# Q's and K's biases first in DVE's fifth woven f-iteration, spaced weight transfers, and V's projection a quarter later

## The chip, the cores and the metric

The kernel runs on one core of a Trainium2 chip. The metric is device time in microseconds from start to end of one launch; lower is better. Five engines work at once from instruction streams of their own and wait for each other by semaphores: TensorE (PE, matmuls), VectorE (DVE), ScalarE (ACT), GpSimd (POOL) and SyncE (SP, which here issues all ordinary DMAs, in order). An instruction that waits holds up all that stands behind it on its engine.

## The reference

The inputs are 64 blocks of 128 tokens of width 256, with a context of the same shape. Cut to what matters:

```python
def reference(x, ctx, g_xattn, g_ffn, ...):
    # cross-attention: 16 heads of 16, biases on q, k, v and the output, rope on q and k
    q = rope(layernorm(x) @ Wq.T + bq); k = rope(ctx @ Wk.T + bk); v = ctx @ Wv.T + bv
    out = softmax(q @ k.T * 16**-0.5) @ v
    x = x + tanh(g_xattn) * (out @ Wo.T + bo)
    # experts: each of 16 takes its 64 best tokens of each block
    h = layernorm(x)
    probs = softmax_over_experts(silu(h @ router_w1) @ router_w2)
    weights, idx = top_k(probs.transpose, 64); weights = weights / (sum(weights) + 1e-9)
    y = (silu(h[idx] @ w1) * (h[idx] @ w2)) @ w3
    return x + tanh(g_ffn) * scatter_add(idx, y * weights)
```

## The kernel before

Everything is written by hand in one order for each engine. Every matrix product is done as three fp16 products of a high and a low half (`three_pass`), so a value that PE has made is copied by ACT (the high half) and again by DVE (what is left, the low half) before PE reads it.

The program has two stretches. In the first, `for t in range(FIRST, START)` with t from -5 to 15, attention runs alone: iteration t works on several blocks at once, each at another step, and is written as four quarters. In the quarters PE takes the scores of four heads (`scores`), turns the probabilities (`turn_p`), weighs V by them (`weigh_v`), and between these the projections of later blocks: `project_qk(t + 3)`, `project_v(t + 2)` and, for x and the context, transposes (`turn_x(t + 3)`). ACT's copy of these transposes, `x_high(t + 3)`, stands on ACT between the exponentials `exps(t, 0)` and `exps(t, 1)`.

In the second, woven stretch, `for u in range(UNITS)` with `for f in range(FC)`, PE runs the experts: u counts 128 pairs of an expert and a group of 8 blocks, f the four quarters of the hidden width. Attention for later blocks is woven in: one iteration t takes two u, so eight f-iterations, numbered s from 0 to 7. "The fifth" is s = 4.

The names that the change touches:

- `bias_qk` (DVE, tile `qk`) reads the bank that `project_qk` filled on PE at s = 3, adds the biases and writes `qk`. It first waits for `s_rot_sin`: POOL must have read the previous block's `qk`, which `rotate_sin` (tile `rot_b`) does at s = 3 of the same iteration.
- `weighted` (DVE, tile `Y`) takes the result of `down` out of its bank and scales it. PE's `select`, after `up_gate` at s = 4, waits for it by `s_y_sb`; then `slots_of` (DVE) waits for `select`.
- `route_2` (PE, tile `aT`, 16 columns) stands behind `up_value` at s = 4 and writes into the bank that `bias_qk` empties, so `m_free` makes it wait for `s_qk_sb`.
- `p_low` (DVE) makes low halves of the probabilities, from t = 24 on in the tile named `w_raw` at line 1337; earlier, and with attention alone, in `PT`.
- `keep_split` writes an expert's split weights back to memory (`w_split`, 512 KB, line 394), `load` brings the next raw ones (`w_raw`, 512 KB, line 389). `turn_h`, `turn_att` and `turn_qk` are transposing DMAs; PE's `route_1` waits for `hT` of `turn_h`.
- `v_high` (ACT) and `v_low` (DVE) empty V's bank after `project_v`, and `project_v` of a block waits for `v_low` of the block before it.
- `split_weights` is a chain of five instructions on POOL, once for each group of 8 blocks.

Of the kernel before, what the change touches and what calls it, by code (L numbers as in the profile page):

```python
# [27 lines left out]
START = 16  # L28
# [21 lines left out]
def flamingo_kernel(nc, io):  # L50
# [14 lines left out]
    with ctx:  # L65
# [310 lines left out]
        def _(sp):  # L376
# [11 lines left out]
            def load(m, e):  # L388
                sp.dma_start(raw[m][:, :, :], src[m][e]).then_inc(w_in[m], 16)
# [59 lines left out]
            def load_x(n):  # L449
                if has(n):  # L450
                    need(sp, s_xn_ready, n - 1)
                    sp.wait_ge(s_x_in_done, 16 * n)
                    sp.dma_start(x_in[:, n % 2, :], io["x"][n]).then_inc(s_x_in_done, 16)

            def turn_qk(n):
                if has(n):
                    sp.wait_ge(s_qk_lo, n + 1)
                    need(sp, s_scores, 4 * (n - 1))
                    need(sp, s_qT_in, 16 * n)
                    for e in range(2):  # L460
                        need(sp, s_kT_in[e], 16 * n)
                    sp.dma_start_transpose(QT[:, n % 2, :, :], QS[:, :, :, :].rearrange("p h s d -> p (h s d)")
                                           ).then_inc(s_qT_in, 16)
                    for e in range(2):
                        sp.dma_start_transpose(KT[:, n % 2, e, :, :], K_wide[:, e, :]).then_inc(s_kT_in[e], 16)
# [10 lines left out]
            for t in range(FIRST, START):  # L476
                if t == FIRST + 2:
                    for i, b in enumerate((io["bv"], io["bo"])):
                        sp.dma_start(bvo[:, i, :], b.partition_broadcast(P)).then_inc(s_small_in, 16)
                    for i, g in enumerate((io["g_xattn"], io["g_ffn"])):  # L480
                        sp.dma_start(gates[:, i:i + 1], g.partition_broadcast(P)).then_inc(s_small_in, 16)
                    sp.dma_start(rw1_raw[:, :, :], io["rw1"].rearrange("(c p) h -> p c h", p=P)).then_inc(s_small_in, 16)
                    sp.dma_start(rw2_raw[:, :], io["rw2"]).then_inc(s_small_in, 16)
                    sp.dma_start(iota[:, :], io["iota"]).then_inc(s_small_in, 16)
                    sp.dma_start(rows_in[:, :, :], io["rows"].rearrange("p (n c) -> p n c", c=3)).then_inc(s_small_in, 16)
                    for m in range(3):
                        load(m, 0)
                load_ctx(t + 4)
                turn_h(t - 3)
                load_res(t - 1)  # L490
                store(t - 2)
                turn_att(t - 1)
                load_x(t + 6)
                turn_qk(t + 2)
                if t == 2:
                    for m in range(2):
                        keep_split(m, 0)
                        load(m, 1)

            for u in range(0, UNITS, 2):  # L500
                t = START + u // 2
# [226 lines left out]
        def _(pe):  # L728
# [242 lines left out]
            for t in range(FIRST, START):  # L971
                turn_p(t - 1, 3)
                scores(t, 1)
                weigh_v(t - 1, 2)
                turn_x(t + 3)
                if t == 12:
                    turn_logits(0, t)

                turn_p(t, 0)
                scores(t, 2)  # L980
                weigh_v(t - 1, 3)
                project_out(t - 2)

                turn_p(t, 1)
                scores(t, 3)
                project_qk(t + 3)
                weigh_v(t, 0)
                route_2(t - 4)

                turn_p(t, 2)  # L990
                scores(t + 1, 0)
                weigh_v(t, 1)
                route_1(t - 3)
                project_v(t + 2)
                if t == FIRST + 2:
                    pe.wait_ge(s_small_in, SMALL_IN)
                    for k in range(K):
                        mm = pe.transpose(banks[4][:, k * P:(k + 1) * P], bvo[:, 0, k * P:(k + 1) * P], ident[:, :])
                    mm.then_inc(s_bvT_ps, 1)
                    pe.wait_ge(s_bvT_lo, 1)  # L1000
                    three_pass(pe, banks[5][:, 0:D], lambda a, k: bvT[:, a, k, :],
                               lambda b, k: WT4[:, 3, b, k, :], range(K)).then_inc(s_bias_ps, 1)
                    pe.wait_ge(s_rw_lo, 2)
                    pe.wait_ge(s_bias_sb, 1)
# [311 lines left out]
        def _(dve):  # L1316
# [218 lines left out]
            for t in range(FIRST, START):  # L1535
                chosen = FIRST_PIECES[t] if t in FIRST_PIECES else [()] * 4
                p_low(t - 1, 2)
                for piece in chosen[0]:
                    routing(0, piece)
                route_gate(t - 4)  # L1540
                if t > FIRST:
                    x_stats(t + 5)
                minima(t, 1)
                if t > FIRST:
                    x_moments(t + 5)

                p_low(t - 1, 3)
                x_low(t + 3)
                for piece in chosen[1]:
                    routing(0, piece)  # L1550
                minima(t, 2)

                divide(t - 1)
                p_low(t, 0)
                att_out(t - 1)
                add_att(t - 2)
                for piece in chosen[2]:
                    routing(0, piece)
                minima(t, 3)
                h_stats(t - 2)  # L1560

                p_low(t, 1)
                bias_qk(t + 3)
                h_moments(t - 2)
                logits(t - 4)
                v_low(t + 1)
                for piece in chosen[3]:
                    routing(0, piece)
                minima(t + 1, 0)
                norm_h(t - 2)  # L1570
                if t == FIRST + 2:
                    dve.wait_ge(s_rw_hi, 2)
                    low(rw1[:, LO, :, :], rw1_raw[:, :, :], rw1[:, HI, :, :], W_UP).then_inc(s_rw_lo, 1)
                    low(rw2[:, LO, :], rw2_raw[:, :], rw2[:, HI, :], W_UP).then_inc(s_rw_lo, 1)
                    dve.wait_ge(s_tanh_done, 1)
                    dve.tensor_scalar(x_scale[:, :], tanh_g[:, 0:1], 1.0 / (W_UP * ATT_UP), None,
                                      ALU.mult).then_inc(s_scales_set, 1)
                    dve.tensor_scalar(w_scale[:, :], tanh_g[:, 1:2], 1.0 / W_UP, None,
                                      ALU.mult).then_inc(s_scales_set, 1)
                    dve.wait_ge(s_bvT_hi, 1)  # L1580
                    low(bvT[:, LO, :, :], banks[4][:, 0:D].rearrange("p (k q) -> p k q", k=K), bvT[:, HI, :, :],
                        ATT_UP).then_inc(s_bvT_lo, 1)
                    dve.wait_ge(s_bias_ps, 1)
                    dve.scalar_tensor_tensor(out=bias[:, :], in0=banks[5][:, 0:D], scalar=1.0 / (W_UP * ATT_UP),
                                             in1=bvo[:, 1, :], op0=ALU.mult, op1=ALU.add).then_inc(s_bias_sb, 1)
                    dve.wait_ge(s_bias_hi, 1)
                    low(bias_lo[:, :], bias[:, :], bias_hi[:, :], W_UP).then_inc(s_bias_lo, 1)
                    dve.wait_ge(s_bias_lo, 1)
                    dve.tensor_scalar(bias_row0[:, :], bias_hi[:, :], ident[:, 0:1], None,
                                      ALU.mult).then_inc(s_bias_half, 1)  # L1590
                    dve.wait_ge(s_bias_half, 1)
                    dve.scalar_tensor_tensor(out=bias_row[:, :], in0=bias_lo[:, :], scalar=ident[:, 1:2],
                                             in1=bias_row0[:, :], op0=ALU.mult, op1=ALU.add).then_inc(s_bias_set, 1)
                    dve.wait_ge(s_scales_set, 2)
                    dve.wait_ge(s_small_in, SMALL_IN)
                    for m in range(2):
                        weights(m, 0)
# [5 lines left out]
            for u in range(UNITS):  # L1603
                q, i, t = u // QE, u % QE, START + u // 2
                for f in range(FC):
                    s = 4 * (u % 2) + f
                    g, k = routed(t)
                    if previous(u, f)[0] >= 1:
                        weighted(previous(u, f)[0] - 1, previous(u, f)[1])
                    if s == 0:  # L1610
# [16 lines left out]
                    if s == (4 if by_dma(t - 1) else 3):  # L1627
                        divide(t - 1)
                        att_out(t - 1)
                    if s == 4:  # L1630
                        bias_qk(t + 3)
                    if s == 5:
                        logits(t - 4)
                        h_moments(t - 2)
# [88 lines left out]
```

## Time and profile before

| what | value |
|---|---|
| median of 3 runs | 2703.8 us (2700.0 to 2704.06) |
| the profiled execution's own time | 2705.82 us |
| its span, first to last instruction | 2704.0 us |
| PE busy | 2591.5 us, 96% of the span |
| DVE, ACT, POOL busy | 1886.5, 1577.3, 2081.3 us |
| PE busy, 0 to 235 us | 169.17 us |
| PE busy, 235 to 2690 us | 2420.21 us of 2455 |

The span is what the profile covers; 1.8 us lie around it. Busy time is the time in which an engine ran an instruction of its own, without waits. The first 235 us are about the stretch with attention alone.

### The profile page before, as it was taken

How to read it: one execution, taken by the hardware profiler on the slowest of the kernel's cores; microseconds unless marked ns; L12 is line 12 of the kernel's file. 1: busy time of each engine (PE TensorE's matmuls, PEld its weight loads, DVE VectorE, ACT ScalarE, POOL GpSimd, SP SyncE). 2: the span in 40 equal slices, each digit the busy share in tenths (PEclk: the TensorE clock that was granted, in tenths of full speed). 3: DMA queues.
4: the chain of work that ended last, by engine and by line, in shares of the span. 5: the costliest groups of instructions: out<-in, count | busy, mean ns of one | idle time of the engine just before them, and what ended most of it. 6: DMA issues, size and time to landing. Idle time of an engine off the chain costs nothing. (4 is left out here: it accounts for less than half of the span.)

```text
span 2704.0 us, 61282 instructions
## 1 busy us (share of the span) xinstructions
PE 2591.5 (96%) x20784; PEld 1729.1 (64%) x20784; DVE 1886.5 (70%) x3629; ACT 1577.3 (58%) x3610; POOL 2081.3 (77%) x1994
## 2 busy tenths in 40 slices
PE   6788999999999999999999999999999999999997
PEld 5675666666666666666666666666666666666664
DVE  5787888877777777777777777777777655555443
ACT  5787676665665565565565556556556544444442
POOL 5776888877878887887888788788788776676666
PEclk9888999999999999999999999999999999999999
DMA  5766888878878878787877887888888755555554
GB/s 139 160 135 154 218 208 208 217 152 179 179 156 188 169 162 183 167 175 170 175 173 164 189 171 160 183 167 169 174 165 182 167 137 127 125 125 127 125 125 90
DMA packets 627636, 442.21 MB, mean 164 GB/s; under 512 B 461440, under 2 KB 569984, under 8 KB 627328
## 3 DMA queue, kind: packets, MB, share of 16 engines
q1 hardware_dynamic: 553600, 371.15, 53.7%
q0 software_dynamic: 73728, 67.14, 20.9%
q8 instruction: 171, 2.80, 0.4%
q14 instruction: 137, 1.12, 0.1%
HBM read 228.43 MB, written 100.66 MB: 122 GB/s over the span
## 5 line engine op out<-in xcount | busy, mean ns | idle before, releaser
L45 PE MATMUL bank<-X,W 128*128 128x512 f16 x6144 | 1455.1, 379 | 1.5 <-ACT X L1093 1.5
L675 POOL DMA_INDIRECT out_dram<-Y,slot_row x512 | 822.4, 1606 | 177.0 <-issue 88.8
L45 PEld LDWEIGHTS bank<-X,W 128*128 128x128 f16 x6144 | 583.2, 98 | 544.0 <-issue 1.9
L664 POOL TENSOR_TENSOR U<-sg,U 128x512 f16<-128x512 f32 x512 | 650.3, 1270 | 344.1 <-ACT U L1093 341.8
L45 PE MATMUL bank<-W,U 128*128 128x256 f16 x6144 | 754.0, 272 | 3.3 <-DVE Y L1503 1.7
L45 PEld LDWEIGHTS bank<-W,U 128*128 128x128 f16 x6144 | 589.6, 98 | 99.4 <-DVE Y L1503 2.6
L1518 DVE SCALAR_TENSOR_TENSOR sg<-sg,bank 128x512 f32<-128x512 f32 x512 | 351.3, 686 | 414.7 <-ACT sg L1216 413.1
L1093 ACT ACTIVATE U<-sg 128x512 f16<-128x512 f32 x512 | 322.7, 630 | 532.3 <-DVE sg L1525 528.7
L1216 ACT ACTIVATE sg<-bank 128x512 f32<-128x512 f32 x512 | 305.7, 597 | 321.0 <-PE bank L45 317.9
L1503 DVE TENSOR_SCALAR Y<-bank,slots 128x256 f32<-128x256 f32 x512 | 245.9, 480 | 241.6 <-PE bank L45 240.0
L1093 ACT ACTIVATE X<-bank 128x512 f16<-128x512 f32 (+1 forms) x513 | 302.7, 596 | 186.5 <-PE bank L925 177.7
L1525 DVE SCALAR_TENSOR_TENSOR sg<-bank,sg 128x512 f32<-128x512 f32 x512 | 349.8, 683 | 19.3 <-DVE sg L1518 0.5
L1121 ACT ACTIVATE Pr<-bank,mn 128x128 f32<-128x128 f32 x1024 | 291.5, 374 | 13.6 <-DVE mn L1331 13.4
L925 PE MATMUL bank<-pick,H 128*128 128x256 f16 x1024 | 196.0, 275 | 1.8 <-DVE pick L1492 1.4
L45 PE MATMUL bank<-WT,xT 128*128 128x256 f16 x1152 | 152.7, 280 | 26.4 <-DVE V L1318 15.1
L1331 DVE TENSOR_REDUCE mn<-bank 128x4 f32<-128x512 f32 x256 | 174.4, 681 | 4.3 <-PE bank L784 4.1
L1492 DVE TENSOR_TENSOR pick<-POS,iota 128x512 f16<-128x512 f16 x128 | 169.0, 1322 | 0.0
L1337 DVE TENSOR_TENSOR w_raw<-Pr,w_raw 128x512 f16<-128x512 f32 x160 | 168.2, 1051 | 0.0
L45 PEld LDWEIGHTS bank<-V,PT 128*128 128x128 f16 x3072 | 112.5, 97 | 62.9 <-DVE PT L1342 20.1
L45 PEld LDWEIGHTS bank<-WT,xT 128*128 128x128 f16 x1152 | 109.3, 100 | 55.0 <-DVE V L1318 17.3
L45 PE MATMUL bank<-V,PT 128*128 128x17 f16 x3072 | 116.4, 171 | 13.7 <-DVE PT L1342 13.1
L602 POOL TENSOR_TENSOR rot_b<-qk,rope 128x256 f32<-128x256 f32 x128 | 117.8, 1155 | 0.0
(125 smaller groups left out, 2620.8 us busy)
## 6 DMA issues: line engine op xcount, KB each, us to landing
W<-w_split SPq DMA_DIRECT2D x336, 512.0 KB, 6.1
w_raw<-in_w_dram SPq DMA_DIRECT2D x48, 512.0 KB, 5.1
w_split<-W SPq DMA_DIRECT2D x48, 512.0 KB, 3.6
x_in<-in_x_dram SPq DMA_DIRECT2D x64, 128.0 KB, 3.3
c_in<-in_ctx_dram SPq DMA_DIRECT2D x64, 128.0 KB
x_res<-in_x_dram SPq DMA_DIRECT2D x64, 128.0 KB
out_dram<-x SPq DMA_DIRECT2D x64, 128.0 KB, 2.7
out_dram<-Y,slot_row POOLq DMA_INDIRECT x512, 3.9
```

What stands on the lines that cost most here:

```text
L45: mm = eng.matmul(out, stationary(a, k), moving(b, k), start=(first and n == 0), stop=(last and n == len(todo) - 1), skip_group_check=True)
L664: pool.tensor_tensor(U[:, u % 2, LO, f, :], sg[:, f % 2, :], U[:, u % 2, HI, f, :], ALU.subtract).then_inc(s_u_lo, 1)
L675: pool.indirect_dma_start(out=out_rows, out_offset=bass.IndirectOffsetOnAxis(ap=slot_row[:, u % 2, t:t + 1], axis=0), in_=Y[:, t, :], in_o ...
L925: mm = pe.matmul(dst[:, 256 * k:256 * (k + 1)], H[:, n % RING, half, k * P:(k + 1) * P], pick[:, q % 2, b // 2, :, b % 2, :], start=True, ...
L1093: return act.activation(out, in_, ACT.Copy, scale=scale)
L1121: a = act.activation(Pr[:, c % 2, h, :], S_bank(n, c)[:, h * P:(h + 1) * P], ACT.Exp, bias=mn[:, c % 2, h:h + 1], scale=-1.0)
L1216: act.activation(sg[:, f % 2, :], G_ps[:, :], ACT.Tanh, scale=0.5 / W_UP).then_inc(s_th_done, 1)
L1331: dve.tensor_reduce(mn[:, c % 2, :], S_bank(n, c)[:, :].rearrange("p (h k) -> p h k", h=4), AX_X, ALU.min).then_inc(s_min_done, 1)
L1492: dve.tensor_tensor(pick[:, q % 2, b2, :, :, :], pos.rearrange("p b i -> p i b").unsqueeze(3).broadcast_to([P, QE, 2, TOP]), iota[:, :].un ...
L1503: dve.tensor_scalar(Y[:, t, :], Y_ps[:, 0:D], slots[:, u % 2, t, 0:1], None, ALU.mult).then_inc(s_y_sb, 1)
L1518: dve.scalar_tensor_tensor(out=sg[:, f % 2, :], in0=sg[:, f % 2, :], scalar=1.0, in1=G_ps[:, :], op0=ALU.add, op1=ALU.mult).then_inc(s_gat ...
L1525: dve.scalar_tensor_tensor(out=sg[:, f % 2, :], in0=V_ps[:, :], scalar=0.5 / (W_UP * W_UP), in1=sg[:, f % 2, :], op0=ALU.mult, op1=ALU.mul ...
```

## The change

Three edits. On DVE, `bias_qk(t + 3)` moves to the head of the f-iteration with s = 4. With attention alone, four weight transfers that were issued together at t = 2, behind `turn_qk`, are issued one each at t = 2, 4, 6 and 8, ahead of `turn_qk`. Also there, `project_v` moves on PE from the end of an iteration to the first quarter of the next, ahead of `turn_x`, and `v_low` on DVE from the fourth quarter to the first quarter of the next; ACT's `v_high` stays. The last iteration (t = 15) does both places, so that the woven stretch finds what it found.

```diff
@@ block.sync, attention alone
                 load_x(t + 6)
+                if t in (2, 6):
+                    keep_split(t // 4, 0)
+                if t in (4, 8):
+                    load(t // 4 - 1, 1)
                 turn_qk(t + 2)
-                if t == 2:
-                    for m in range(2):
-                        keep_split(m, 0)
-                        load(m, 1)
@@ block.tensor, attention alone
                 weigh_v(t - 1, 2)
+                project_v(t + 1)
                 turn_x(t + 3)
...
                 route_1(t - 3)
-                project_v(t + 2)
+                if t == START - 1:
+                    project_v(t + 2)
@@ block.vector, attention alone
                 p_low(t - 1, 2)
+                v_low(t)
...
                 logits(t - 4)
-                v_low(t + 1)
+                if t == START - 1:
+                    v_low(t + 1)
@@ block.vector, woven
                     g, k = routed(t)
+                    if s == 4:
+                        bias_qk(t + 3)
                     if previous(u, f)[0] >= 1:
                         weighted(previous(u, f)[0] - 1, previous(u, f)[1])
...
-                    if s == 4:
-                        bias_qk(t + 3)
```

DVE in the woven stretch, from the end of s = 3 to s = 4 of an iteration with t over 24, before:

```order
L1525 SCALAR_TENSOR_TENSOR sg<-bank,sg 128x512
L1503 TENSOR_SCALAR Y<-bank,slots 128x256
L1337 TENSOR_TENSOR w_raw<-Pr,w_raw 128x512
L1511 TENSOR_REDUCE slots<-bank 64x8 x2
L1374 RECIPROCAL den<-bank 128x16
L1380 SCALAR_TENSOR_TENSOR att<-bank,den 128x256
L1418 SCALAR_TENSOR_TENSOR qk<-bank,bqk 128x512
L1518 SCALAR_TENSOR_TENSOR sg<-sg,bank 128x512
```

The same place of the changed kernel, whose lines are numbered two higher:

```order
L1527 SCALAR_TENSOR_TENSOR sg<-bank,sg 128x512
L1420 SCALAR_TENSOR_TENSOR qk<-bank,bqk 128x512
L1505 TENSOR_SCALAR Y<-bank,slots 128x256
L1339 TENSOR_TENSOR w_raw<-Pr,w_raw 128x512
L1513 TENSOR_REDUCE slots<-bank 64x8 x2
L1376 RECIPROCAL den<-bank 128x16
L1382 SCALAR_TENSOR_TENSOR att<-bank,den 128x256
L1520 SCALAR_TENSOR_TENSOR sg<-sg,bank 128x512
```

The biases (`qk`) have passed five steps, among them `Y`, for which PE's `select` waits.

PE with attention alone, from V's projection (`bank<-WT,xT` x6) into the next iteration, before:

```order
L45 MATMUL bank<-WT,xT 128x256 x6
L795 MATMUL bank<-ident,Pr 128x128 x4
L784 MATMUL bank<-KT,QT 128x128 x4
L45 MATMUL bank<-V,PT 128x17 x12
L827 MATMUL bank<-ident,xn 128x128 x2
L829 MATMUL bank<-ident,c_in 128x128 x2
```

And of the changed kernel, after the end of the iteration:

```order
L784 MATMUL bank<-KT,QT 128x128 x4
L45 MATMUL bank<-V,PT 128x17 x12
L45 MATMUL bank<-WT,xT 128x256 x6
L827 MATMUL bank<-ident,xn 128x128 x2
L829 MATMUL bank<-ident,c_in 128x128 x2
```

V's projection has passed a turn, scores and a weighing, and stands directly ahead of the transposes of x and the context.

SP's queue at t = 2, before: the four weight transfers stand in one piece behind the transposes of Q and K.

```order
L453 DMA x_in<-in_x_dram 128x256
L462 DMA_TRANSPOSE QT<-QS 128x8x128
L465 DMA_TRANSPOSE KT<-KS 128x8x128 x2
L394 DMA w_split<-W 128x2048
L389 DMA w_raw<-in_w_dram 128x2x512
L394 DMA w_split<-W 128x2048
L389 DMA w_raw<-in_w_dram 128x2x512
```

SP's queue at t = 2 of the changed kernel: one transfer, ahead of these transposes; the other three stand at the same place of iterations 4, 6 and 8.

```order
L453 DMA x_in<-in_x_dram 128x256
L394 DMA w_split<-W 128x2048
L462 DMA_TRANSPOSE QT<-QS 128x8x128
L465 DMA_TRANSPOSE KT<-KS 128x8x128 x2
L417 DMA c_in<-in_ctx_dram 128x256
L424 DMA_TRANSPOSE hT<-H 128x4x128
```

## Rows read from the trace of the kernel before

**Rows 1.** the page's second part: busy tenths in 40 slices of the span

```profile
PE   6788999999999999999999999999999999999997
```

**Rows 2.** waits of PE, 300 to 2100 us (total, times, longest)

```profile
PE bank L45 <- DVE qk L1418: 22.8, 37, 1.1
```

**Rows 3.** timeline of all engines, 904 to 912 us: an ordinary iteration (start, length, engine)

```profile
904.51 1.47 PE L45 MATMUL bank<-WT,xT 128*128 128x256 f16 x12
...
905.02 1.96 POOL L602 TENSOR_TENSOR rot_b<-qk,rope 128x256 f32<-128x256 f32 x2
...
907.33 0.48 DVE L1503 TENSOR_SCALAR Y<-bank,slots 128x256 f32<-128x256 f32 x1 [1.93 <-PE bank L45]
...
908.64 0.24 PE L966 MATMUL bank<-AUX,pick 128*128 128x12 bf16 x4
...
909.96 0.68 DVE L1418 SCALAR_TENSOR_TENSOR qk<-bank,bqk 128x512 f32<-128x512 f32 x1
...
910.79 0.22 PE L45 MATMUL bank<-rw,aT 128*128 128x16 f16 x3 [0.59 <-DVE qk L1418]
```

**Rows 4.** timeline, 506 to 510 us: POOL is late, rows of three engines

```profile
506.54 1.97 POOL L602 TENSOR_TENSOR rot_b<-qk,rope 128x256 f32<-128x256 f32 x2
...
507.16 0.25 PE L966 MATMUL bank<-AUX,pick 128*128 128x12 bf16 x4
...
508.62 0.69 DVE L1418 SCALAR_TENSOR_TENSOR qk<-bank,bqk 128x512 f32<-128x512 f32 x1 [0.79 <-POOL rot_b L602]
```

**Rows 5.** timeline, 827.5 to 832 us: POOL is late again

```profile
827.68 2.51 POOL L602 TENSOR_TENSOR rot_b<-qk,rope 128x256 f32<-128x256 f32 x2
...
828.23 0.72 DVE L1337 TENSOR_TENSOR w_raw<-Pr,w_raw 128x512 f16<-128x512 f32 x1
...
829.13 0.25 PE L966 MATMUL bank<-AUX,pick 128*128 128x12 bf16 x4
```

**Rows 6.** timeline, 335 to 341 us: an early iteration

```profile
335.67 1.96 POOL L602 TENSOR_TENSOR rot_b<-qk,rope 128x256 f32<-128x256 f32 x2
...
338.46 0.25 PE L966 MATMUL bank<-AUX,pick 128*128 128x12 bf16 x4
```

**Rows 7.** timeline of DVE, 65 to 106 us: its additions of Q's and K's biases

```profile
65.86 0.68 DVE L1418 SCALAR_TENSOR_TENSOR qk<-bank,bqk 128x512 f32<-128x512 f32 x1
...
77.05 0.68 DVE L1418 SCALAR_TENSOR_TENSOR qk<-bank,bqk 128x512 f32<-128x512 f32 x1
...
94.62 0.68 DVE L1418 SCALAR_TENSOR_TENSOR qk<-bank,bqk 128x512 f32<-128x512 f32 x1
...
104.70 0.68 DVE L1418 SCALAR_TENSOR_TENSOR qk<-bank,bqk 128x512 f32<-128x512 f32 x1
```

**Rows 8.** timeline of PE, 77 to 86 us

```profile
84.81 0.82 PE L45 MATMUL bank<-hT,rw 128*128 128x128 f16 x6 [7.16 <-DMA hT<-H]
```

**Rows 9.** line 394, split weights kept, 0 to 300 us: issue to landing

```profile
DMA to landing us min/median/max: 3.0/3.7/7.7
```

**Rows 10.** line 389, raw weights loaded, 0 to 300 us: issue to landing

```profile
DMA to landing us min/median/max: 4.3/5.2/8.1
```

**Rows 11.** waits of SP's queue, 0 to 300 us (total, times, longest)

```profile
SPq L462 <- POOL KS L658: 34.5, 14, 4.3
```

**Rows 12.** waits of DVE, 0 to 300 us (total, times, longest)

```profile
DVE V L1318 <- ACT V L1093: 19.9, 17, 2.4
```

**Rows 13.** timeline, 117.4 to 122 us: V's projection with attention alone

```profile
118.15 0.62 ACT L1093 ACTIVATE PT<-bank 128x512 f16<-128x512 f32 x1
118.31 0.43 DVE L1318 SCALAR_TENSOR_TENSOR V<-bank,V 128x256 f16<-128x256 f32 x1 [1.00 <-ACT V L1093]
...
118.80 0.83 PE L45 MATMUL bank<-WT,xT 128*128 128x256 f16 x6 [0.85 <-DVE V L1318]
...
119.57 0.68 DVE L1342 TENSOR_TENSOR PT<-bank,PT 128x512 f16<-128x512 f32 x1
...
121.30 0.60 ACT L1093 ACTIVATE xT<-bank 128x512 f16<-128x512 f32 x1 [0.29 <-PE bank L829]
```

## The prediction, made before the run

> **What bounds the kernel.** I read the tenths of the span first [rows 1]: behind the fourth slice PE is busy at nine tenths or more to the end, with attention alone at six to eight. So the kernel is two kernels. Woven, PE's own stream sets the time, and only a wait of PE itself counts; idle time of DVE, ACT or POOL costs nothing there. With attention alone no engine is full, and what counts is the chain from block to block.
>
> The waits of PE in the woven stretch then name one target: for DVE's `qk` PE waited 37 times, 22.8 us in all [rows 2]. The timeline of an ordinary iteration shows how [rows 3]. The projection of Q and K ends at 904.51 + 1.47 = 905.98. DVE sits idle 1.93 us until `Y` can start at 907.33, does four more things, and adds the biases only at 909.96. PE has long passed `select` (908.64) and stands 0.59 us before `route_2` (910.79), for nothing but that addition.
>
> **Biases first: what goes and what comes.** The instruction is the same 0.68 us; only its place changes, so DVE gets no longer. Its old place is free for the gate. What goes is the 22.8 us.
>
> What comes is a wait at the new place. The biases must wait for PE's projection (905.98) and also for POOL's `rot_b`, 905.02 + 1.96 = 906.98 [rows 3]. Once, in the iteration at 508 us, the trace shows that wait: `rot_b` ended at 506.54 + 1.97 = 508.51, DVE started at 508.62, 0.11 later [rows 4]. Everything on DVE now queues behind it, `Y` first, and PE's `select` waits for `Y`. From the end of `rot_b` to the end of `Y` I count 0.11, 0.68 and 0.48, less 0.07 for the overlap of two DVE instructions: 1.2 us. In the ordinary iteration that is 908.18, before `select` at 908.64. So nothing is lost there: DVE's idle 1.93 us hide the addition, with 0.46 us to spare. If that cover were gone, each 0.1 us would be PE's.
>
> It is gone in some iterations. Right after a group's routing POOL runs `split_weights` and is behind. At 508 us `Y` would end at 508.51 + 1.2 = 509.71 where `select` stood at 507.16: 2.6 us that PE loses [rows 4]. In four later ones, of which one is shown, `rot_b` ran to 827.68 + 2.51 = 830.19 against a `select` at 829.13 [rows 5]. There `rot_b` took 0.55 us more than elsewhere, and DVE's `w_raw` (0.72 us) fell into it. In the changed kernel DVE stands still while it waits, so I take 1.96 us: `rot_b` ends at 829.64, `Y` at 830.84, loss 1.7 us. With 2.51 it would be 2.3 us; I take the lower, since the cause would be absent. Four times 1.7 is 6.8.
>
> The Trainium skill ("SBUF — State Buffer", section "Who interferes with whom") says that a DVE instruction with two inputs in SBUF contends with a GpSimd instruction that reads SBUF, and that the loser blocks fully. By that rule the 0.55 us go, as I took it; without it the loss would be 9.0 us instead of 6.8, and the term below 8.4 instead of 10.6.
>
> In five early iterations DVE and POOL are later against PE because DVE still splits weights: `rot_b` ends at 335.67 + 1.96 = 337.63, `Y` at 338.83, `select` stood at 338.46 [rows 6]: 0.37 us each, 1.9 in all. For six more, where the same difference comes out at 0.1 to 0.4, I charge 0.9 as an estimate. Sum of the woven part: 22.8 - 2.6 - 6.8 - 1.9 - 0.9 = 10.6 us gained. Bounds: 22.8 if `select` never waits, 8.4 if `rot_b` stays slow.
>
> **Spaced transfers.** The additions of the biases mark the iterations with attention alone [rows 7]: 11.19, 17.57 and 10.08 us from one to the next. The middle one holds the 7.16 us in which PE waited for `hT` [rows 8]; `hT` was issued behind the four transfers. Against the mean of its neighbours, 10.64, it cost 6.9 us. That goes. In return four iterations each get one transfer, ahead of Q's and K's transposes. Below, its cost is nothing: SP already stands there waiting for POOL's `KS`, 34.5 us in 14 waits, 2.5 us each [rows 11], which is room for the issue and most of the flight. Above, it is the part of a landing (medians 3.7 and 5.2 us [rows 9, 10]) that sticks out of those 2.5 us: 1.2 and 2.7, twice each, 7.8 in all. I take 0.8 each, 3.2, nearer to nothing, because Q's and K's turns are wanted only in the next iteration. Net 3.7 us gained, between 6.9 gained and 0.9 lost.
>
> **V's projection.** What goes is DVE's wait for ACT's copy of V, 19.9 us in 17 waits [rows 12], and PE's wait behind it. But with attention alone a wait counts only if the chain runs through it. At 118 us [rows 13]: ACT's `PT` ends at 118.77, so the low half `PT` on DVE, held back until 119.57 by V and the minima, can start up to 0.8 us earlier, and PE can weigh V that much earlier. Next in PE's line, though, now stand V's six matmuls, 0.83 us, and only then the transposes for which ACT's `xT` (121.30) waits, and with it the next exponentials. 0.8 us won, 0.83 spent: zero. V's low half on DVE is 0.43 us either way. I take 0. Bounds: a quarter of the 19.9 us either way, 5 us.
>
> **Sum.** 10.6 + 3.7 + 0 = 14.3 us. The profiled execution took 2705.82 (its span of 2704.0 and 1.8 around it), so 2691.5 by it; the median of the runs is 2.0 below the profiled one, so 2689.5, rounded to 2690.
>
> **Rivals.**
> (1) V pays as well. If the chain runs through DVE's wait more often than I read, half of the 19.9 us come back: 2680. For it speaks that all four engines work near their limit there; against it the row of `xT`, which waits for PE already.
> (2) V costs. If V's six matmuls delay `xT` in 16 iterations by the full 0.83 us and the earlier low half wins nothing, 13.3 us are lost: 2703. Against it: the 0.8 us above.
> (3) The transfers cost their whole landing: 2 x 3.7 + 2 x 5.2 = 17.8 against 6.9 gained, so 10.9 lost and with the woven 10.6 it is 2703.5, no change. It needs Q's and K's transposes to be on the chain; SP's waits speak against that. The Trainium skill ("DMA: Bandwidth & Descriptors", section "Queues, rings and completion order") says that each DMA engine consumes the descriptors of a queue's ring in order. By that rule a transpose issued behind a transfer starts behind it, which is this rival; the trace agrees so far that `hT` behind four transfers came 7.16 us late.
> (4) Slower. DVE's wait for `rot_b` spreads to all 44 full woven iterations, as at 827 us: 44 x 1.7 = 74.8 lost, 22.8 won, 52 in all, and 3.7 back: 2752. It begins where `rot_b` ends 0.46 us later than now and turns an iteration's sign at 0.46 + 0.59 = 1.05 us. For it: in the late iterations POOL is there already. Against it: POOL's part at s = 3 is released by DVE's earlier `Y`, which the change leaves where it was.
>
> **How the numbers follow.** Forecast 0.59, alone 2684 to 2697; rival (1) 0.15, (2) 0.10, (3) 0.10, (4) 0.06. The measurement can tell about 0.2%, 5.4 us, from no change. Faster by more: nearly all of the forecast and of (1), with little of (2) and (3): 0.74. Within: the rest of these, 0.19. Slower: (4) and a little of (3), 0.07. The range goes from 2678, where (1) ends, to 2703, where (2) ends; (4), most of (3) and the tails stay outside, 0.2.
>
> **What would show it.** After: the row of PE waiting for `qk` is gone or nearly; in five iterations, one per group of POOL's split weights, PE waits 1.7 to 2.6 us at `select` for `Y`, and DVE's `qk` waits for `rot_b`. With attention alone no wait for `hT` near 7 us, DVE's V without a wait, ACT's `xT` with more wait than now, and iterations of the same length. I am wrong if PE waits at `select` in ordinary iterations, or if iterations with attention alone change by over 0.3 us each.

## The result: 2674.5 us, and the profile after

The changed kernel takes **2674.47 us** (median of 5 runs, 2673.62 to 2674.54), the kernel before 2702.94 in the runs beside it (5, 2700.0 to 2704.06). The ratio is 0.9895, 95% interval 0.988 to 0.9909: faster by 28.5 us. The forecast was 2690, a gain of 14.3, with a range from 2678 to 2703. The sign was right, the size is twice the forecast, and the time lies 3.5 us below the range.

The profiled execution of the changed kernel took 2674.47 us, its span 2672.6. PE in the 40 slices, which answers to [rows 1]:

```profile
PE   6878999999999999999999999999999999999997
```

The picture is as before: woven, PE is at nine tenths and more. The waits of PE from 280 to 2100 us answer to [rows 2] (total, times, longest; in the list of before the wait for `qk` is the same 37 times and 22.8 us from 280 us on):

```profile
PE bank L966 <- DVE Y L1505: 10.2, 11, 2.4
```

The row for `qk` is gone. In its place PE waits 11 times for `Y` ahead of `select` (L966), 10.2 us in all. By these two rows the woven part would have won 22.8 - 10.2 = 12.6 us. It won much more, and PE's own timeline shows where. First the ordinary iteration before, what [rows 3] leave out (start, length, engine: up_gate of s = 4, up_value, `down`, and up_gate of s = 5):

```profile
907.35 1.46 PE L45 MATMUL bank<-X,W 128*128 128x512 f16 x6
...
908.75 1.46 PE L45 MATMUL bank<-X,W 128*128 128x512 f16 x6
...
911.02 1.47 PE L45 MATMUL bank<-W,U 128*128 128x256 f16 x12
...
912.55 1.46 PE L45 MATMUL bank<-X,W 128*128 128x512 f16 x6
```

And the same iteration after: the projection of Q and K (894.08), `select` (898.21), the six matmuls of up_value (898.31), `route_2` (899.60), `down` (899.68), up_gate of s = 5 (901.21).

```profile
894.08 1.47 PE L45 MATMUL bank<-WT,xT 128*128 128x256 f16 x12
...
898.21 0.25 PE L966 MATMUL bank<-AUX,pick 128*128 128x12 bf16 x4
898.31 1.46 PE L45 MATMUL bank<-X,W 128*128 128x512 f16 x6
899.60 0.22 PE L45 MATMUL bank<-rw,aT 128*128 128x16 f16 x3
899.68 1.47 PE L45 MATMUL bank<-W,U 128*128 128x256 f16 x12
...
901.21 1.46 PE L45 MATMUL bank<-X,W 128*128 128x512 f16 x6
```

From the start of the projection to the start of up_gate it is 912.55 - 904.51 = 8.04 us before and 901.21 - 894.08 = 7.13 after. So 0.91 us go, where the row of before showed an idle time of 0.59. Over all 45 woven iterations that hold a projection of Q and K, this stretch, from the start of the projection to the start of up_gate at s = 5, adds up to 361.1 us before and 339.6 after: 21.5 us less. On the other engines the same iteration went as forecast; its timeline there:

```profile
894.58 1.97 POOL L602 TENSOR_TENSOR rot_b<-qk,rope 128x256 f32<-128x256 f32 x2
...
896.65 0.69 DVE L1420 SCALAR_TENSOR_TENSOR qk<-bank,bqk 128x512 f32<-128x512 f32 x1 [1.68 <-POOL rot_b L602]
...
897.26 0.47 DVE L1505 TENSOR_SCALAR Y<-bank,slots 128x256 f32<-128x256 f32 x1
```

`rot_b` ends at 896.55, DVE starts the biases 0.10 later, and `Y` ends at 897.73, 0.48 us ahead of `select`: the cover was 0.46 by the forecast.

In four later iterations POOL is late, as in [rows 5]. Before, PE's projection and its next up_gate stood there at

```profile
825.00 1.47 PE L45 MATMUL bank<-WT,xT 128*128 128x256 f16 x12
...
833.04 1.24 PE L45 MATMUL bank<-X,W 128*128 128x512 f16 x5
```

8.04 us apart. After, PE's rows of that iteration:

```profile
814.69 1.47 PE L45 MATMUL bank<-WT,xT 128*128 128x256 f16 x12
...
820.54 0.26 PE L966 MATMUL bank<-AUX,pick 128*128 128x12 bf16 x4 [1.56 <-DVE Y L1505]
...
823.55 1.46 PE L45 MATMUL bank<-X,W 128*128 128x512 f16 x6
```

Now it is 8.86 us, 0.82 longer, and PE stands 1.56 us at `select`. The other engines' rows name the reason:

```profile
817.33 1.97 POOL L602 TENSOR_TENSOR rot_b<-qk,rope 128x256 f32<-128x256 f32 x2
...
819.40 0.69 DVE L1420 SCALAR_TENSOR_TENSOR qk<-bank,bqk 128x512 f32<-128x512 f32 x1 [3.82 <-POOL rot_b L602]
820.01 0.47 DVE L1505 TENSOR_SCALAR Y<-bank,slots 128x256 f32<-128x256 f32 x1
```

DVE stood still for 3.82 us until `rot_b` ended at 819.30. That `rot_b` took 1.97 us, not the 2.51 of [rows 5].

With attention alone the biases now come at (timeline of DVE, to set beside [rows 7])

```profile
67.45 0.68 DVE L1420 SCALAR_TENSOR_TENSOR qk<-bank,bqk 128x512 f32<-128x512 f32 x1
...
77.34 0.68 DVE L1420 SCALAR_TENSOR_TENSOR qk<-bank,bqk 128x512 f32<-128x512 f32 x1
...
88.61 0.68 DVE L1420 SCALAR_TENSOR_TENSOR qk<-bank,bqk 128x512 f32<-128x512 f32 x1
...
99.19 0.68 DVE L1420 SCALAR_TENSOR_TENSOR qk<-bank,bqk 128x512 f32<-128x512 f32 x1
```

so the steps are 9.89, 11.27 and 10.58 us, and the 17.57 is gone. The waits of three engines in the first 300 us: for `hT` in PE's list, for ACT's copy of V in DVE's, which answers to [rows 12], and for PE in ACT's list.

```profile
PE bank L45 <- DMA hT<-H: 4.9, 4, 2.2
```

```profile
DVE V L1320 <- ACT V L1095: 1.2, 2, 0.7
```

```profile
ACT xT L1095 <- PE bank L829: 25.2, 18, 5.4
```

The longest wait for `hT` is 2.2 us (7.16 in [rows 8]), and DVE's wait for ACT's copy of V falls from 19.9 us to 1.2, while its wait for ACT's `PT` grows from 1.7 to 7.3. And ACT waits 25.2 us before `xT`, where the list of before had

```profile
ACT xT L1093 <- PE bank L829: 17.3, 16, 5.6
```

### The profile page after: what moved, and what is told of

Its sections match the earlier page's. It is cut to its first block and busy times, and to the rows that moved or that the text cites. A ratio compares the mean times of both kernels' runs of the same rounds, so it can differ in the third digit from the quotient of the medians.

```text
span 2672.6 us, 61282 instructions
## 1 busy us (share of the span) xinstructions
PE 2581.4 (97%) x20784; PEld 1724.4 (65%) x20784; DVE 1880.7 (70%) x3629; ACT 1574.3 (59%) x3610; POOL 2077.2 (78%) x1994
## 5 line engine op out<-in xcount | busy, mean ns | idle before, releaser
L1339 DVE TENSOR_TENSOR w_raw<-Pr,w_raw 128x512 f16<-128x512 f32 x160 | 158.1, 988 | 0.0
L45 PEld LDWEIGHTS bank<-WT,xT 128*128 128x128 f16 x1152 | 109.7, 100 | 41.1 <-ACT r_z L1112 11.9
```

Source lines behind the costliest of these rows:

```text
L45: mm = eng.matmul(out, stationary(a, k), moving(b, k), start=(first and n == 0), stop=(last and n == len(todo) - 1), skip_group_check=True)
```

## The experiments

**Which part brought it.** Three kernels make one part of the change each. The 28 us could come from all three, or from one that had been priced wrongly. Theory A: a wait of PE is worth more than the idle time in its row, and the surplus is woven. Theory B, the rival: a wait is worth what the row shows, and the surplus comes from attention alone.

**e1_bias_first**: the kernel before, with DVE's biases alone.

```diff
                     g, k = routed(t)
+                    if s == 4:
+                        bias_qk(t + 3)
                     if previous(u, f)[0] >= 1:
...
-                    if s == 4:
-                        bias_qk(t + 3)
                     if s == 5:
```

> The kernel before with the DVE edit alone. Theory A: PE's 37 waits for qk were worth more than the idle time shown, 0.9 us each instead of 0.59 (from the start of Q's and K's projection to the first up_gate of s = 5 it is 8.04 us before and 7.13 after), so about 33 us go and some 12 come back as waits at select: about 21 us faster than before, near 2682 us. Rival B: the waits were worth what the rows show, 22.8 us, and the surplus lies with attention alone: about 11 us faster, near 2692 us.

Measured: 2681.3 us (2679.02 to 2683.04) beside 2702.78 of before, ratio 0.9924 (0.9911 to 0.9938). That is 21.5 us, twice the 10.6 of the forecast's woven part. PE's waits at `select` are those of the changed kernel, 11 times and 10.1 us in all.

**e2_spaced**: the spaced transfers alone.

```diff
+                if t in (2, 6):
+                    keep_split(t // 4, 0)
+                if t in (4, 8):
+                    load(t // 4 - 1, 1)
                 turn_qk(t + 2)
-                if t == 2:
-                    for m in range(2):
-                        keep_split(m, 0)
-                        load(m, 1)
```

> The kernel before with the spaced weight transfers alone. Theory A: the one stretched iteration loses 6 us and the four spaced transfers cost next to nothing: about 6 us faster, 2697 us. Rival B, in which the surplus lies with attention alone: 10 us or more faster together with the next run. If each spaced transfer costs 0.8 us, as predicted: 3.7 us faster, 2699 us.

Measured: 2697.55 us (2694.64 to 2701.16), ratio 0.9982 (0.9973 to 0.9991): 5.2 us, by the interval 2.4 to 7.3. Timeline of DVE, its additions of the biases:

```profile
67.85 0.68 DVE L1418 SCALAR_TENSOR_TENSOR qk<-bank,bqk 128x512 f32<-128x512 f32 x1
...
78.41 0.68 DVE L1418 SCALAR_TENSOR_TENSOR qk<-bank,bqk 128x512 f32<-128x512 f32 x1
...
88.87 0.68 DVE L1418 SCALAR_TENSOR_TENSOR qk<-bank,bqk 128x512 f32<-128x512 f32 x1
...
99.31 0.68 DVE L1418 SCALAR_TENSOR_TENSOR qk<-bank,bqk 128x512 f32<-128x512 f32 x1
```

The steps are 10.56, 10.46 and 10.44 us, though two of the four transfers (issued at 69.17 and 91.72 us) fall into this stretch. The neighbours in [rows 7], without any, had a mean of 10.64. A spaced transfer cost nothing that these rows show. A part of the 5.2 us may be PE's clock: from 0 to 235 us the granted clock was 0.88 of full speed in the profile before and 0.92 in e2's. But e6 below, with the same spaced transfers, has 0.88 there, and its gains add all the same.

**e3_v**: V's projection alone.

```diff
                 weigh_v(t - 1, 2)
+                project_v(t + 1)
                 turn_x(t + 3)
...
-                project_v(t + 2)
+                if t == START - 1:
+                    project_v(t + 2)
...
                 p_low(t - 1, 2)
+                v_low(t)
...
-                v_low(t + 1)
+                if t == START - 1:
+                    v_low(t + 1)
```

> The kernel before with V's projection and its low half in the first quarter alone. Theory A: 0.8 us won and 0.83 spent in an iteration, so 0 to 3 us faster, 2700 to 2703 us. Rival B: 6 us or more faster.

Measured: 2701.72 us (2699.9 to 2702.96), ratio 0.9998 (0.9989 to 1.0007): no change that can be told. ACT's wait ahead of `xT` grew here too (list of ACT's waits, 0 to 300 us), to

```profile
ACT xT L1095 <- PE bank L829: 23.3, 18, 5.7
```

from 17.3. This fits the trade of the forecast, that what DVE gets earlier, `xT` gets later; that the two cancel is read from the time, not from these totals. The three parts add up: 21.5 + 5.2 + 1.1 = 27.8 of 28.5 us. The surplus is woven; B falls.

**e4_route2_later**: the kernel before, DVE's order untouched. The same wait of PE is taken away at its other end: `route_2` moves behind `down` in PE's order, so that the biases have arrived when it comes.

```diff
                             weigh_v(t, 0)
-                        route_2(t - 4)
...
                     if u:
                         down(u - 1, f)
+                    if s == 4:
+                        route_2(t - 4)
```

> The kernel before with one other edit on PE: at s = 4, route_2 stands behind the first down product instead of ahead of it. DVE's order is that of before. PE then reaches route_2 about 1.3 us later and should not wait for qk any more, and nothing is put ahead of Y. Theory A: an ordinary iteration falls by 0.9 us, and with no waits at select about 33 us go: 2670 us. Rival B: 22.8 us go at most: 2680 us.

Measured: 2669.38 us (2668.05 to 2671.27), ratio 0.9881 (0.9866 to 0.9896): 33.4 us. No wait for `qk` is left in PE's list, and for `Y` one of 0.3 us. The ordinary iteration, PE's rows of the projection, `down`, `route_2` and up_gate:

```profile
895.43 1.47 PE L45 MATMUL bank<-WT,xT 128*128 128x256 f16 x12
...
900.96 1.47 PE L45 MATMUL bank<-W,U 128*128 128x256 f16 x12
902.27 0.22 PE L45 MATMUL bank<-rw,aT 128*128 128x16 f16 x3
...
902.56 1.46 PE L45 MATMUL bank<-X,W 128*128 128x512 f16 x6
```

902.56 - 895.43 = 7.13 us again. Another cure, which touches nothing but the waiting `route_2`, gives the same 0.91 us an iteration. 37 times 0.91 are 33.7 us, and the measured time fell by 33.4. So the 22.8 us of [rows 2] were worth about 33.4. Against e1 it is 11.9 us more: that is what `select` costs where DVE's biases come first.

**e5_bias_second, e7_second_and_r2, e6_r2_later_all**: three versions meant to keep the gain and lose the wait at `select`. e5 is the changed kernel with the biases behind `Y` in DVE's order; e7 is e5 with e4's edit on top; e6 is the kernel before with e4's edit, the spaced transfers and V's projection, DVE's woven order left as it was.

The edit of e5, against the changed kernel:

```diff
+                    if previous(u, f)[0] >= 1:
+                        weighted(previous(u, f)[0] - 1, previous(u, f)[1])
                     if s == 4:
                         bias_qk(t + 3)
-                    if previous(u, f)[0] >= 1:
-                        weighted(previous(u, f)[0] - 1, previous(u, f)[1])
```

> The changed kernel with the biases directly behind Y at s = 4 instead of ahead of it. Y no longer waits for POOL, and the biases still end before PE is at route_2 in ordinary iterations. If the waits at select cost what their rows and the split iterations say (10 to 12 us), these go: near 2663 us. If PE lost there nothing that it does not lose elsewhere, for example at route_2 in the iterations where POOL is late: near 2670 us or no change.

Measured: 2666.5 us (2663.59 to 2669.83) beside 2703.49 of before, ratio 0.9865 (0.985 to 0.988): 37.0 us, 3.5 us short of the 2663 expected. `Y` is ahead of the wait now, and the next thing behind it on DVE is late instead, `slots`, which `down` waits for (PE's waits, then PE's timeline in the late iteration of 820 us):

```profile
PE bank L45 <- DVE slots L1513: 3.6, 4, 0.9
```

```profile
813.99 1.47 PE L45 MATMUL bank<-W,U 128*128 128x256 f16 x12 [0.90 <-DVE slots L1513]
```

Four waits of 0.9 us in place of `select`'s. And in the iteration that stood at 508 us before, PE now waits 1.32 us ahead of the weighing of V, for DVE's `PT`, which stands behind the biases too.

> The changed kernel with the biases behind Y and route_2 behind the first down product. If either edit already takes PE's whole wait, no faster than the better of the two before: 2663 us. If iterations with POOL late still make PE wait at route_2 in the first of them, 1 to 2 us faster than that one.

Measured: 2666.88 us (2665.02 to 2668.9), ratio 0.9861 (0.9846 to 0.9876): 36.6 us, also short of the 2663 expected. The four waits stay, 4.0 us in all, in PE's list without a releaser, and the wait for `PT` in the iteration at 508 us is now 2.10 us. Moving `route_2` as well brings nothing on top of e5: the biases are early already, and what is late is behind them on DVE.

> The kernel before with the spaced transfers, V's projection in the first quarter, and route_2 behind the first down product; DVE's woven order is that of before. The edits touch different stretches, so their gains should add: 33 + 5 + 1 = 39 us, near 2664 us. If they do not add, nearer to 2669 us.

Measured: 2663.25 us (2661.74 to 2664.3), ratio 0.9849 (0.9835 to 0.9862): 40.2 us, the fastest of all, 11.2 us under the changed kernel. 33.4 + 5.2 + 1.1 is 39.7, so the parts add here too. Of the wait at `select` one is left, 0.3 us, as in the kernel before.

**e8_odd**: e2 with the four transfers in odd iterations, to see whether SP's own wait for `KS` is what hides them.

```diff
+                if t in (3, 7):
+                    keep_split(t // 4, 0)
+                if t in (5, 9):
+                    load(t // 4 - 1, 1)
```

> The kernel before with the spaced transfers alone, at t = 3, 5, 7 and 9 instead of 2, 4, 6 and 8. If what hides them is SP's wait for KS, which stands at the even t in the trace of before, each should now stick out by 1 to 2.5 us: no faster than before, 2700 to 2704 us. If the DMA engines have room in every iteration: as at the even t, near 2697.5 us.

Measured: 2699.11 us (2694.4 to 2701.04), ratio 0.9983 (0.9974 to 0.9992): 4.4 us, the same as e2 within the intervals. But e8 does not answer its question, because SP's wait moved along. Behind the transfers at t = 5, 7 and 9 SP waits for `KS` here as well, 0.9, 1.2 and 1.0 us; in e2 it does so behind those at t = 2, 4 and 6, 1.7, 0.3 and 0.6 us. The wait at t = 7 (waits of SP's queue, 122.5 to 125 us):

```profile
SPq L462 <- POOL KS L658: 1.2, 1, 1.2
```

Waits of PE for `hT`, in e2, e8 and e3, whose four transfers still go out together:

```profile
PE bank L45 <- DMA hT<-H: 5.6, 4, 1.9
```

```profile
PE bank L45 <- DMA hT<-H: 7.6, 5, 2.1
```

```profile
PE bank L45 <- DMA hT<-H: 12.8, 4, 8.0
```

With one transfer at a time the longest wait for `hT` is 1.9 and 2.1 us; with four together it is 8.0 here and 7.16 in [rows 8].

## Why the prediction was right in sign and half in size

**The step that failed** is the first term of the sum, "What goes is the 22.8 us." It was worth 33.4 us (e4). The wait was read rightly, its price wrongly. The idle time in PE's row begins where the last matmul's row ends. But in a stream without waits the next group starts before that end. After the change `route_2` starts at 899.60, while up_value's row ends at 898.31 + 1.46 = 899.77: 0.17 us earlier. And from `route_2` to `down` it takes 0.08 us in the stream, but 911.02 - 910.79 = 0.23 where PE had stood: 0.15 more. 0.59 + 0.17 + 0.15 = 0.91, the difference of the two iterations. The first of these could be read before: the six matmuls of 907.35 last 1.46, and `select` follows 1.29 after their start. So "22.8 if `select` never waits" was no bound either. With 33.4 in its place the forecast would have been 2679, inside the range. The rest of the way to 2674.5 is small terms: 1.5 us more from the transfers, 1.1 from V, which is not told from nothing, and 0.9 by which the kernel before ran faster beside it (2702.94 against 2703.8).

The Trainium skill ("Perfetto Trace Analysis", section "Identifying the Most-Contended Engine") says that the busy share of matmuls is not a good measure of how close a kernel is to roofline, because pipelined matmuls look smaller in the trace. Here their rows rather overlap, 1.46 long with the next start 1.29 later, and the idle time between them is no good measure either: 0.59 us for 0.91.

**The wait at `select`** was sized well in sum: 12.2 us by the forecast (2.6, 6.8, 1.9 and 0.9), 11.9 by e4 against e1, 11.2 by e6 against the changed kernel. In part that is luck, for the iteration at 508 us cost 4.1 us instead of 2.6 (below). The eleven waits stand where they were foreseen: that one, the four late ones, and six of 0.25 us, five of them early. Of the late iterations the forecast said 1.7 us; 8.86 against the 7.13 of an iteration without a wait is 1.73. The woven sum is then 33.4 - 11.9 = 21.5 against 10.6.

The choice of 1.96 for `rot_b` held: it took 1.97 with DVE standing still. The Trainium skill's rule gives this ("SBUF — State Buffer", section "Who interferes with whom"), and the trace agrees with it beyond this one case. Before, `rot_b` takes 1.96 us in the iteration of [rows 6], where DVE's minima, `sg` and `Y` run inside it, and 1.97 in that of [rows 4], where `slots` does. In the changed kernel it takes 2.51 us once more, in the iteration at 2030 us, and there `w_raw` runs inside it:

```profile
2029.35 2.51 POOL L602 TENSOR_TENSOR rot_b<-qk,rope 128x256 f32<-128x256 f32 x2
...
2030.57 0.72 DVE L1339 TENSOR_TENSOR w_raw<-Pr,w_raw 128x512 f16<-128x512 f32 x1
```

**Spaced transfers**: 5.2 us measured, 3.7 forecast, inside its bounds of 6.9 gained and 0.9 lost. The interval, 2.4 to 7.3 us, holds the forecast too, so the time does not tell whether 0.8 us for each transfer was too much; DVE's steps show no such cost. The reason given, that SP's wait for `KS` covers them, stays open, since e8 moved that wait along with the transfers. What shows is only that with single transfers PE's longest wait for `hT` is about 2 us.

**V's projection**: forecast 0, measured 1.1 us faster with an interval that holds 0. The waits moved as described, DVE's for V away and ACT's ahead of `xT` from 17.3 to 25.2 us. The iterations kept their length: the eleven steps of DVE's biases behind the stretched one take 11.57 us each before (from 94.62 us), 11.37 in the changed kernel (from 88.61) and 11.22 in e1 (from 96.10), where nothing there was changed.

**The rivals.** (1) would have given 2680 and stands nearer to the result by number alone; its mechanism fell with e3. (2) fell with e3, (3) with e2 and e8 (its 2703.5 should read 2704.1: 2703.8 - 10.6 + 10.9). (4) did not come: PE waited for `Y` 11 times, not 44, since POOL's `rot_b` kept its place against PE, 0.51 us behind the start of the projection before and 0.50 after.

## What to carry to other kernels

Price a wait of the engine that sets the time by start against start over one repeated stretch, with the wait and without it, not by the idle time printed in its row; PE's printed idle time was too small here by 0.32 us at each wait ahead of `route_2`. If the consumer of a late value is not urgent, move the consumer back on the waiting engine (33.4 us here) rather than the producer forward on an engine that then waits itself (21.5 us). And a bound from above must be made from something other than the row that the forecast itself is made from.

## What had not been expected of the hardware

**A long wait cost PE its clock as well.** In the iteration that stood at 508 us before, PE now waits 2.43 us at `select`. PE's rows:

```profile
501.33 0.26 PE L966 MATMUL bank<-AUX,pick 128*128 128x12 bf16 x4 [2.43 <-DVE Y L1505]
501.45 1.95 PE L45 MATMUL bank<-X,W 128*128 128x512 f16 x6
...
503.64 2.45 PE L45 MATMUL bank<-W,U 128*128 128x256 f16 x12
```

The six matmuls behind it take 1.95 us instead of 1.46, and twelve of `down` 2.45 instead of 1.47 [rows 3 have PE's usual lengths for twelve]: 1.5 us on top of the wait. The table by stretches has the granted clock in the column PEclk:

```profile
core 0: us, PE busy (x) PEld busy (x) DVE busy (x) ACT busy (x) POOL busy (x), PEclk, DMA share, GB/s
501.30:502.20 0.90, 0.87 (x8) 0.50 (x9) 0.85 (x4) 0.01 (x1) 0.10 (x1) 1.00 0.00 0
502.20:502.70 0.50, 0.50 (x3) 0.15 (x1) 0.50 (x1) 0.50 (x2) 0.50 (x1) 0.57 0.00 0
502.70:503.20 0.50, 0.50 (x3) 0.16 (x2) 0.50 (x2) 0.50 (x1) 0.50 (x2) 0.50 0.15 33
...
505.50:506.00 0.50, 0.50 (x6) 0.43 (x4) 0.50 (x1) 0.00 (x0) 0.50 (x1) 0.82 0.01 0
506.00:506.60 0.60, 0.60 (x8) 0.57 (x7) 0.55 (x3) 0.00 (x0) 0.60 (x1) 1.00 0.00 0
```

It is still 1.00 (2.4 GHz) up to 502.20, when PE has been at work again since 501.33, then 0.50 (1.2 GHz), and 1.00 again from 506.00. The mixed stretches, 0.57 and 0.82, put the fall at about 502.3 and the rise at about 505.7: some 3.4 us at half speed. e1 repeats it: 2.41 us at `select` until 509.03, a granted clock of 1.00 to 510.0 and of 0.50 from there to 513.0. In the late iterations, where PE stands 1.56 us, the same table shows no fall:

```profile
820.00:822.00 2.00, 1.46 (x13) 0.75 (x13) 1.92 (x7) 0.60 (x3) 1.09 (x2) 1.00 0.00 0
822.00:824.00 2.00, 2.00 (x21) 1.60 (x20) 2.00 (x6) 0.97 (x4) 2.00 (x2) 1.00 1.09 142
```

In e7 PE stands 2.10 us for `PT` in the same iteration, and the clock stays at 1.00 there too (494 to 508 us). So in this kernel the wait of 2.43 us cost 4.1 us, 11.97 from projection to up_gate against 7.91 for the same iteration of e6, and the one of 1.56 us cost 1.73. What decides between them no run here shows.

**Single transfers of 512 KB among the transposes** were nearly free with attention alone (e2's steps of 10.44 to 10.56 us), though all go out on SP's queue, while with four in a row PE waited 7 to 8 us for `hT`.
